# The order of a product's 512 columns: V, U and score products read and written in runs from two or four parts of the row

**Profiler page.** The page is one execution under the profiler, slowest core; times in us unless marked ns, Lnnn a source line. Parts: engine busy times, 40 slices in busy tenths (PEclk is TensorE's granted clock), DMA queues, the critical chain, the costliest instruction groups (busy, mean ns, idle before and its releaser), DMA issues.

```text
span 2149.4 us, 29401 instructions
## 1 busy us (share of the span) xinstructions
PE 2122.9 (99%) x9296; PEld 1747.0 (81%) x9296; DVE 1632.5 (76%) x3793; ACT 781.3 (36%) x1415; POOL 621.3 (29%) x406
## 2 busy tenths in 40 slices
PE   7999999999999999999999999999999999999999
PEld 5888888888888888888888888888888888888887
DVE  6867788687877778778687886778868787777855
ACT  4243342423425233252333424334242342523421
POOL 3140422404233042431414314042240423304222
PEclk9999999999999999999999999999999999999999
DMA  6333233332232332324232333323333223233211
GB/s 145 76 94 83 55 101 65 92 79 59 98 78 78 79 81 88 66 78 98 78 94 43 98 79 91 85 52 105 61 95 79 59 98 78 78 79 79 77 40 59
DMA packets 215369, 172.02 MB, mean 80 GB/s; under 512 B 8432, under 2 KB 205040, under 8 KB 207216
## 3 DMA queue, kind: packets, MB, share of 16 engines
q1 hardware_dynamic: 212592, 169.64, 31.6%
q10 hardware_dynamic: 2688, 1.58, 0.3%
HBM read 137.63 MB, written 33.55 MB: 80 GB/s over the span
## 4 chain that ended last, share of the span: by engine, by line
PE 94%; DVE 4%; issue 1%; ACT 1%; DMA 1%; SPq 0%; POOL 0%; DVEq 0%; ACTq 0%
PE work L803 21%; PE work L802 21%; PE work L801 21%; PE o_ps L801 10%; PE o_ps L803 10%; PE o_ps L802 10%; DVE pT_lo L732 1%; DVE res L697 1%; DVE prob L670 1%; DMA xn<-in_x_dram 1%; ACT e_sb L447 1%; DVE row_inv L690 0%; DVE gathered L524 0%; SPq L234 0%; DVE total L517 0%
## 5 line engine op out<-in xcount | busy, mean ns | idle before, releaser
L725 DVE TENSOR_TENSOR prob<-e_sb,prob 128x512 f32<-128x512 f32 x256 | 212.3, 829 | 282.2 <-ACT e_sb L447 281.2
L801 PE MATMUL o_ps<-v_hi,pT_hi 128*128 128x512 f32 x1024 | 399.9, 390 | 9.3 <-DVE res L697 9.3
L802 PE MATMUL o_ps<-v_lo,pT_hi 128*128 128x512 f32 x1024 | 398.7, 389 | 0.0
L803 PE MATMUL o_ps<-v_hi,pT_lo 128*128 128x512 f32 x1024 | 398.6, 389 | 0.0
L801 PE MATMUL work<-hT_hi,uT_hi 128*128 128x512 f32 x1024 | 398.3, 389 | 0.0
L802 PE MATMUL work<-hT_lo,uT_hi 128*128 128x512 f32 x1024 | 398.3, 389 | 0.0
L803 PE MATMUL work<-hT_hi,uT_lo 128*128 128x512 f32 x1024 | 398.3, 389 | 0.0
L351 POOL TENSOR_TENSOR prob_sum<-prob 128x512 f32<-128x512 f32 x32 | 41.6, 1300 | 1030.9 <-DVE prob L725 1030.9
L351 POOL TENSOR_TENSOR prob_sum<-prob_sum,prob 128x512 f32<-128x512 f32 x192 | 270.4, 1408 | 224.3 <-DVE prob L725 224.3
L447 ACT ACTIVATE e_sb<-work,s_col 128x512 f32<-128x512 f32 x256 | 175.7, 686 | 381.9 <-PE work L803 381.2
L670 DVE STREAM_TRANSPOSE prob<-adj_in 128x512 f32<-128x512 f32 x256 | 281.2, 1099 | 19.0 <-POOL prob_sum L351 19.0
(11 more groups left out here) (87 smaller groups left out, 3038.9 us busy)
## 6 DMA issues: line engine op xcount, KB each, us to landing
adj_in<-in_adj_dram SPq DMA_DIRECT2D x256, 256.0 KB, 4.5
res<-in_x_dram SPq DMA_DIRECT2D x32, 1024.0 KB, 4.8
xn<-in_x_dram SPq DMA_DIRECT2D x126, 256.0 KB, 5.6
out_dram<-res SPq DMA_DIRECT2D x31, 1024.0 KB, 4.5
res<-in_L_gnn_Wv_w_dram SPq DMA_DIRECT2D x1, 1024.0 KB, 11.6
out_dram<-res SPq DMA_DIRECT2D x4, 256.0 KB, 2.7
adj_in<-in_L_gnn_Wk_w_dram SPq DMA_DIRECT2D x2, 256.0 KB, 6.5
xn<-in_x_dram ACTq DMA_DIRECT2D x2, 256.0 KB, 5.5
```

Source lines behind the costliest of these rows:

```text
L725: dve.tensor_tensor(prob[:, u % RING], e_sb[:, u % 2], prob[:, u % RING], ALU.mult).then_inc(prob_ready, 1)
L801: pe.matmul(out_ps, lhs_hi, rhs_hi, start=first, stop=False)
L802: pe.matmul(out_ps, lhs_hi, rhs_lo, start=False, stop=False)
L803: return pe.matmul(out_ps, lhs_lo, rhs_hi, start=False, stop=last)
```

**Starting point.**

| | before |
|---|---|
| median of 3 runs | 2152.48 us (2151.63 to 2155.23) |
| the profiled execution's own time | 2151.28 us |
| its span | 2149.4 us |
| mean granted TensorE clock | 0.997 |
| TensorE matmuls: busy, instructions | 2122.9 us (99%), 9296 |
| TensorE weight loads: busy | 1747.0 us (81%) |
| VectorE busy | 1632.5 us (76%) |
| ScalarE busy | 781.3 us (36%) |
| GpSimd busy | 621.3 us (29%) |
| DMA | 172.02 MB, mean 80 GB/s |

**Reference program.**

```python
h = jnp.maximum(_layernorm(x, axis=-1), 0.0)
query = einsum('bnd,od->bno', h, Wq_w) + Wq_b
keyt  = einsum('bnd,od->bno', h, Wk_w) + Wk_b
value = einsum('bnd,od->bno', h, Wv_w) + Wv_b
weight = adj * jnp.exp(einsum('bqd,bkd->bqk', query, keyt))
weight = weight / jnp.sum(weight, axis=2, keepdims=True)
return x + einsum('bqk,bkd->bqd', weight, value)
```

**Patch.** The columns of the moving operands and of the output are given to the matmul through a view. With `(parts, run)`, the 512 columns are seen as `parts` equal parts, and the matmul takes `run` columns of the first part, `run` of the second, and so on, then the next `run` of each. V takes runs of 16 from 2 parts, U runs of 16 from 4, scores runs of 64 from 2, and the weighted sum is left in the plain order. Operand and output go in the same order, so that every column ends where it did.

```diff
+    V_ORDER, U_ORDER, SCORE_ORDER, SUM_ORDER = (2, 16), (4, 16), (2, 64), (1, BANK)
...
-            def product(out_ps, lhs_hi, lhs_lo, rhs_hi, rhs_lo, first, last):
+            def interleaved(cols, parts, run):
+
+                return cols.rearrange("p (a l k) -> p l a k", a=parts, k=run)
+
+            def product(out_ps, lhs_hi, lhs_lo, rhs_hi, rhs_lo, first, last, parts=1, run=BANK):
+
+                if parts > 1:
+                    out_ps, rhs_hi, rhs_lo = (interleaved(t, parts, run) for t in (out_ps, rhs_hi, rhs_lo))
...
-                                   hT_hi[:, c, queries], hT_lo[:, c, queries], c == 0, c == CH - 1)
+                                   hT_hi[:, c, queries], hT_lo[:, c, queries], c == 0, c == CH - 1, *SCORE_ORDER)
...
-                                   v_hi[:, i], v_lo[:, i], i == 0, i == TILES - 1)
+                                   v_hi[:, i], v_lo[:, i], i == 0, i == TILES - 1, *SUM_ORDER)
...
-                                       wvT_hi[:, c], wvT_lo[:, c], c == 0, c == CH - 1)
+                                       wvT_hi[:, c], wvT_lo[:, c], c == 0, c == CH - 1, *V_ORDER)
...
-                                       hT_hi[:, c, cols], hT_lo[:, c, cols], c == 0, c == CH - 1)
+                                       hT_hi[:, c, cols], hT_lo[:, c, cols], c == 0, c == CH - 1, *U_ORDER)
```

**Estimate beforehand.** The prediction took TensorE to bound the kernel, with 6144 reordered matmuls on the chain; saving 1.5 ns on each gave 2152 - 9 = 2143 us, 8 times in 10 between 2100 and 2166.

**Effect.** New time over old: 1.0122, so slower.

The kernel after the change takes 2179.2 us (2178.11 to 2180.05) against 2152.39 us before, a ratio of 1.0122 with a 95% interval of 1.0104 to 1.0139: 26.8 us slower. The profiled execution's span went from 2149.4 to 2177.6 us, by 28.2 us. The granted clock stayed (0.998, 0.997 before), and so did the number of instructions (29401).

A forecast was written before the change was run, and what follows sets the result against it.

The forecast's parts named there:

- TensorE sets the time: Whole kernel: TensorE busy 99% of the span, waits about 22 us, so any change per matmul reaches the end in full.
- VectorE has the slack to take a slightly faster TensorE: In the products' stages: VectorE was claimed to have slack, so it would keep up with slightly faster matmuls; no size given.
- the saving of 1.5 ns a matmul: V, U and scores: 6144 matmuls each start 1.5 ns sooner through the new column order, 9 us less.
- The 13 ns: Per matmul, time that is neither columns nor a wait; if all tied to address order, the gain would be 80 us.
- the distance was alike for three kinds of moving operand: Matmul starts: equal spacing speaks for a fixed cost of a matmul or its weight load, untouched by order.
- The rival with one column's time: V, U and scores: every jump between parts costs 0.42 ns, 51 us in all, giving 2204 us; no separate chance.
- The chance of slower: Whole kernel: probability 0.22 that the time rises by over 0.2%.
- any non-contiguous PSUM pattern slows matmuls significantly: PSUM access: a skill page's claim, cited without size; the prediction noted no row showed it and runs stay whole.

**Why the prediction was wrong.**

The prediction said 2143 us, 9 us less than before, and 2100 to 2166 us as the range. The kernel took 2179.2 us, 26.8 us more than before.

The main cause: V reads its 512 moving columns in turn from two halves of the row, 16 columns at a time, and its 1536 matmuls then start 240.0 ns apart in place of 226.7 ns. TensorE is busy for 99% of the span, so these 1536 x 13.33 ns = 20.5 us go to the end. U, in four parts, starts every 231.2 ns and adds 1536 x 4.6 ns = 7.0 us; the scores, with runs of 64, add about 0.5 us. With V alone put back in the plain order the kernel took 2159.9 us against 2179.2 us after the change and 2152.4 us before. With only the operand's read reordered it took 2180.6 us; with only the output's write reordered, 2152.8 us. The loss is in reading the moving operand from SBUF. What in that reading costs the time is open.

Point by point:

- That TensorE sets the time, so that a saving or loss per matmul goes to the end in full, was right for this change. The growths from start to start add up to 28.0 us and the span grew by 28.2 us, while TensorE's waits changed by under 1 us. With V put back 19.3 us of 20.5 came back. It is not exact for any size: with dearer orders in all four products the growths came to some 90 us and the span grew by 87.4 us, while waits of TensorE for VectorE shrank from 9.3 to 5.7 us.
- That VectorE has the slack to take a slightly faster TensorE was not put to the test: TensorE became slower, and ScalarE waited 19 us longer for V.
- The step that failed is the saving of 1.5 ns a matmul on 6144 matmuls, 9 us less. It failed in its sign: the starts of V's matmuls moved 13.3 ns further apart, those of U's 4.6 ns and those of the scores' 0.2 ns, 28.0 us more in all. The 13 ns between 213 ns (512 columns at the granted 2.4 GHz) and 226 ns were taken as something that the order might lower. Ten reordered patterns were measured, and none lay below the plain order. The prediction had itself noted that the distance was alike for three kinds of moving operand, which speaks for a fixed cost; from that the expected saving was zero, and the 1.5 ns had no row behind it.
- The rival with one column's time, 0.42 ns, for every jump between parts, 51 us in all, named the right direction and the right place in the chain, and nearly twice the size. For V the product was right to the tenth: 32 x 0.42 = 13.3 ns, and 13.3 ns were measured. That is a coincidence. For U, with as many jumps, it said 13.3 ns and 4.6 were measured; for the scores 3.3 ns and 0.2 were measured. A fixed charge per jump is not the law: with runs of 8 from two parts, twice as many jumps, the growth was 16.6 ns and not 26.7.
- The chance of slower, 0.22, and an upper end of 2166 us were too low. The profile before had TensorE at 99% and some 22 us of waits, which the change left alone, so an order could lower the time only by making a matmul shorter, for which no row spoke; a cost would land in full.
- The prediction also drew on the Trainium skill, "SBUF — State Buffer", section "Door 1: The DMA port swizzle", for the rule that any non-contiguous PSUM pattern slows matmuls significantly. The runs don't bear it out for this kernel's runs of 16 and 64 columns: with only the PSUM write cut into them the ratio was 1.0003 (0.9993 to 1.0012). The same paragraph has SBUF lines of 16 bytes and a penalty for each access that crosses to a new one. A run of 16 float32 columns is 64 bytes, four whole lines, and crosses as many lines as the plain order does; by that rule the reordered reads would have cost no more than the plain ones, and they cost up to 16.6 ns a matmul (runs of 8 from two parts). The measurements decide in both.

**What to carry to other kernels.**

Where TensorE is on the chain for the whole span, the figure to watch is the distance from one matmul's start to the next within a stage, not the matmul's duration nor TensorE's busy share: both traces read 99%, and 13 ns a matmul were 20.5 us. A moving operand that is read from SBUF in short runs from several parts of a row can cost up to some 7% a matmul, where the change's three orders cost nothing on the PSUM side. So if columns have to be permuted, permuting them in the write is the first thing to try; where the read has to be reordered, measure the pattern (runs of 64 from two parts cost 0.2 ns, runs of 32 already 10.0 ns). An excess over the ideal that is alike in all stages is a fixed cost until a row shows that it moves; don't forecast a share of it as gain.

**What the runs showed of the hardware that was not expected.**

- Reading the fp32r moving operand in runs costs by a rule that isn't monotonic: from four parts of the row, 512 B apart, it adds 4.6 ns with runs of 16 columns and 6.9 ns with runs of 32, while from eight parts, 256 B apart, it adds 12.9 and 10.0 ns.
- The price of a pattern goes with the pattern, not with the tensor or the stage, in the two patterns that were exchanged: V and U with their orders exchanged exchanged their prices to the hundredth of a microsecond (11.52 and 11.11 us for 48 matmuls).
- The distances are sharp. 226.67 ns in the plain order is 544 column times at the granted 2.4 GHz, 240.0 ns is 576: 32 more than the 512 columns in one case, 64 in the other. The Trainium skill, "TensorE: Matmul & The Clock Gate", section "Back-to-back issue gap", gives about 216 ns for 512 columns and isolated matmuls, and about 131 ns for a sustained stream of weight loads and matmuls. The fp32r products here ran at neither pace: over no twelve starts in a row, in any run, was the mean distance under 226 ns.
- In U's four-part order the three matmuls of a product don't pay alike: the first starts 226.7 ns before the next, the second 231.7 ns, the third 235.0 ns (means over 15 graphs), though all three read in the same pattern. V shows nearly the same when it takes that order: 227.5, 231.8 and 234.5 ns. Why is open.
